# Two small transfers of the ALiBi stage, issued by ScalarE in place of SyncE from quad 10 on

### What is the reference?

```python
x = x + 0.5 * lora_ffn(layernorm(x))
x = x + alibi_attention(layernorm(x))       # the stage of the change
x = x + 0.5 * lora_ffn(layernorm(x))
x = x + 0.5 * swiglu_ffn(layernorm(x))
x = x + wide_attention(layernorm(x))
x = x + 0.5 * swiglu_ffn(layernorm(x))

# alibi_attention
scores = einsum('bqhd,bkhd->bhqk', q, k) * hd ** -0.5 + slopes * positions
attn = softmax(where(causal, scores, -1e9), axis=-1)
out = einsum('bhqk,bkhd->bqhd', attn, v).reshape(B, S, D) @ w_out.T + b_out
```

### Which lines change?

From period 9 on, ACT issues the two transfers right behind the copy that makes their source, after a wait for that copy; SP leaves them out. Periods before 9 stay as they were. The transfers themselves and their semaphores are the same.

```diff
+SHIFT_BY_ACT = 9
...
+        def shifts(engine, n):
+            engine.wait_ge(qd.s_shift, n + 1)
+            for strip in range(2):
+                row = SHIFT + 64 * strip
+                engine.dma_start(qd.qa[n % 4][row:row + 1].rearrange("a p (t c) -> a (p t) c", c=P).bitcast(F32),
+                                 qd.shift[8 * strip:8 * strip + 8, n % 2, :].bitcast(F32)
+                                 ).then_inc(qd.s_shifted[n % 2], 16)
...
-                def shifts(n):
-                    sp.wait_ge(qd.s_shift, n + 1)
-                    ...
@@ the loop of SP
-                    if 0 <= n + 1 < QUADS:
-                        shifts(n + 1)
+                    if 0 <= n + 1 < QUADS and n < SHIFT_BY_ACT:
+                        shifts(sp, n + 1)
@@ the loop of ACT
                         if step == 0 and 0 <= n + 1 < QUADS:
                             shift(n + 1)
+                            if n >= SHIFT_BY_ACT:
+                                shifts(act, n + 1)
```

### What does the profiler show before the change?

How to read it: one execution, slowest core, us unless ns; L and a number is a source line. 1 busy time by engine, 2 the same in 40 slices (tenths; PEclk the granted TensorE clock), 3 DMA queues, 4 the chain that set the end, 5 groups by cost and what they waited for, 6 DMA issues and landing times. The chain is left out here.

```text
span 1591.9 us, 24951 instructions
## 1 busy us (share of the span) xinstructions
PE 1526.4 (96%) x8874; PEld 1259.0 (79%) x8874; DVE 935.5 (59%) x2450; ACT 647.2 (41%) x1299; POOL 305.1 (19%) x336
## 2 busy tenths in 40 slices
PE   6999986889989999999999999999999999999899
PEld 6775442577878888888888988888888888898787
DVE  6757776466365655655656556565565565655652
ACT  2226665322324453443534435445344353443331
POOL 3203443331231120210201202112021020120030
PEclk9999998989999999999999999999999999999999
DMA  3265664222020110110101101011011010110011
GB/s 113 71 177 150 199 187 139 75 53 86 2 66 14 40 54 0 53 33 19 53 1 52 40 13 53 13 40 53 0 53 39 14 53 8 45 40 1 0 60 54
DMA packets 79352, 88.14 MB, mean 55 GB/s; under 512 B 16361, under 2 KB 49393, under 8 KB 79297
## 3 DMA queue, kind: packets, MB, share of 16 engines
q1 hardware_dynamic: 79296, 87.42, 18.7%
HBM read 68.04 MB, written 19.23 MB: 55 GB/s over the span
## 5 line engine op out<-in xcount | busy, mean ns | idle before, releaser
L57 PE MATMUL psum<-xt_hi,first_weights 128*128 128x512 f32 x640 | 255.8, 400 | 2.3 <-DVEq L1953 0.8
L59 PE MATMUL psum<-xt_hi,first_weights 128*128 128x512 f32 x640 | 250.4, 391 | 0.0
L58 PE MATMUL psum<-xt_lo,first_weights 128*128 128x512 f32 x640 | 250.2, 391 | 0.0
L1131 POOL TENSOR_TENSOR wide_wo_lo<-wide_stage_o,wide_wo_hi 128x1024 fp32r<-128x1024 f32 x16 | 38.4, 2402 | 713.9 <-ACT wide_wo_hi L1127 713.9
L57 PE MATMUL psum<-wide_wv_hi,xt_hi 128*128 128x256 f32 x512 | 146.4, 286 | 0.0
L57 PEld LDWEIGHTS psum<-xt_hi,first_weights 128*128 128x128 f32 x640 | 120.5, 188 | 32.0 <-issue 3.7
L58 PE MATMUL psum<-wide_wv_lo,xt_hi 128*128 128x256 f32 x512 | 143.2, 280 | 0.0
L59 PE MATMUL psum<-wide_wv_hi,xt_lo 128*128 128x256 f32 x512 | 142.9, 279 | 0.0
L946 ACT ACTIVATE wide_probs<-wide_probs,wide_shift 128x128 f32<-128x128 f32 (+3 forms) x256 | 141.0, 553 | 4.5 <-DVE wide_shift L937 4.5
L59 PEld LDWEIGHTS psum<-xt_hi,first_weights 128*128 128x128 f32 x640 | 120.4, 188 | 25.7
L987 ACT ACTIVATE wide_pt_hi<-psum 128x1280 fp32r<-128x1280 f32 x64 | 79.4, 1240 | 147.1 <-PE psum L980 147.1
(11 more groups left out here) (319 smaller groups left out, 3445.9 us busy)
## 6 DMA issues: line engine op xcount, KB each, us to landing
nat<-L_attn_wq SPq DMA_DIRECT2D x32, 256.0 KB, 3.1
nat<-L_attn_wkv SPq DMA_DIRECT2D x16, 512.0 KB, 3.8
wide_stage_v<-L_attn_wkv SPq DMA_DIRECT2D x16, 512.0 KB, 3.8
wide_stage_o<-L_attn_wo SPq DMA_DIRECT2D x16, 512.0 KB, 3.6
alibi_ka<-alibi_k_rows SPq DMA_DIRECT2D x32, 200.0 KB
alibi_q_rows<-first_weights SPq DMA_DIRECT2D x24, 256.0 KB, 3.1
alibi_k_rows<-first_weights SPq DMA_DIRECT2D x24, 256.0 KB, 3.3
alibi_qa<-alibi_q_rows SPq DMA_DIRECT2D x32, 192.0 KB
```

The costliest lines, as they stand in the source:

```text
L57: pe.matmul(out, w_hi, x_hi, start=first, stop=False)
L58: pe.matmul(out, w_hi, x_lo, start=False, stop=False)
L59: return pe.matmul(out, w_lo, x_hi, start=False, stop=last)
```

### How fast was the old version?

| | |
|---|---|
| median of 3 runs | 1593.98 us (1588.98 to 1596.77) |
| profiled execution, its time | 1593.63 us |
| its span | 1591.9 us |
| granted TensorE clock, mean | 0.985 |
| busy, of the span | PE 96%, PEld 79%, DVE 59%, ACT 41%, POOL 19% |
| DMA queue q1 | 79296 packets, 87.42 MB, 18.7% of 16 engines |
| 121 to 225 us | PE 99.44 us busy, ACT 65.44, DVE 77.94; granted clock 0.98 |
| 225 to 292 us | PE 51.58 us busy, ACT 39.33, DVE 38.21; granted clock 0.87 |

### What happened to the run time?

The edit hardly moved the run time (+0.48%).

| | before | after |
|---|---|---|
| median | 1592.65 us (20 runs) | 1600.74 us (20 runs) |
| ratio to before | | 1.0048, 95% interval 1.0032 to 1.0064 |
| profiled execution, its span | 1591.9 us | 1600.6 us |
| granted TensorE clock, mean of the profiled execution | 0.985 | 0.977 |
| from the copy of quad 10's row to the last raw copy | 301.59 - 218.86 = 82.73 us | 312.38 - 221.23 = 91.15 us |

The change made the kernel 8 us slower. In the profiled executions the loss lies between the first transfer that ACT issues and the end of the quads: that stretch grew by 8.4 us. What else differs between the two spans was there before the change acts (the copy of quad 10's row starts at 221.23 instead of 218.86, 2.4 us later) or goes the other way behind the stage (2.1 us).

A forecast was written before the change was run, and what follows sets the result against it. The prediction took the loop of ACT's exponentials and PE's scores over two score banks to bound the second half of the ALiBi stage. It summed -8.5 - 3 + 7.4 = -4 us, to 1590 us, range 1584 to 1597.

The forecast's parts named there:

- All four waits for the shift row: Heads of quads, second half of the ALiBi stage: PE's four waits, 10.5 us, go; less 0.5 us each, 8.5 us gained.
- ACT's issue costs 1.4 us a quad on the loop: ACT's exponentials loop: six issues of 1.4 us with nothing to hide them, less 1.0 us hidden in the last: 7.4 us.
- PE's slow stretches come from the waits at the heads: PE after head waits: products take 0.79 us instead of 0.50; 1 us back for each of three longest waits, 3 us.
- The strongest way to the other side: ACT's issues take 2 us or more a pair, other pauses keep TensorE slow: about 1597 us; slower by over 0.5%: 0.06.
- the third step: PE after waits at quads' heads: its slow running goes with the waits, 3 us back for the three longest.

### Why was the prediction wrong?

The forecast was 1590 us, 1584 to 1597, and the time was 1600.74. Two of its three terms held as far as the runs show; the third had the wrong sign.

The main cause of the slowdown is TensorE's clock. ACT's issue opens a pause of 1.0 to 2.2 us on PE behind step 1 of five of the six quads, and behind three of these pauses the granted clock falls to its lower level, 1.2 GHz, and stays there for 10 to 21 us. From 235 to 300 us the granted clock was 0.66 instead of 0.87. When repeated products filled the pauses, down to 0.6 us in two quads and 1.2 us in two, and ACT's issue was left as it was, the ratio to the kernel before went from 1.0048 to 0.9973; with the same filling later in the quad, where the pause stays, it was 1.0047. Placed there, the repetition may cost time of its own, but the clock fell behind the pause in all five quads.

- *All four waits for the shift row (which PE needs at the head of a quad) will go, worth 8.5 us.* They went: 10.5 us of waits of PE before, none after, and at the heads of these four quads PE now waits 1.8 us in all, for ACT. Quad 12 starts 0.14 us behind the last exponentials of quad 11.
- *ACT's issue costs 1.4 us a quad on the loop, 7.4 us in all.* Right in size: 1.29 or 1.30 us for both transfers in five quads and 2.23 us in the first, in the first five in front of exponentials that PE waits for; in the sixth PE had other work. That the two terms nearly cancel, -8.5 + 7.4 = -1.1 us, fits what was measured at a like clock. The stretch from the copy of quad 10's row to the last raw copy took 82.7 us before and 81.6 us in the changed kernel with its pauses filled, both with a granted clock of 0.87 from 235 to 300 us; with the kernel before filled as well it took 81.75 us. With both kernels filled their ratios were 0.9973 and 0.9975. So the change by itself is worth next to nothing; the intervals, a quarter of a per cent to each side, leave open whether it gains 1 us.
- *PE's slow stretches come from the waits at the heads and go with them, 3 us back.* This is the step that failed. It took the slow clock for a follower of those waits alone and did not ask what the pause would do that the issue itself opens. With the waits gone the slow stretches did not end: they grew from 17 to 44 us in the profiled executions. The term was not -3 us but +9.5 us: that is what the same stretch took longer in the changed kernel than in the changed kernel with its pauses filled, 91.15 - 81.61. The slow steps give about the same. A full-speed step of the loop takes 1.62 us (261.85 to 263.47 before) and a slow one 2.56 us (252.97 to 255.53 after), so that a us of slow work costs 0.94 / 2.56 = 0.37 us; for the 27 us that the slow stretches grew by, this is an estimate of 10 us.
- *The strongest way to the other side: ACT's issues take 2 us or more, and other pauses keep the slow stretches, 1597 us.* It named other pauses as the cause, but it rested on the dear issues, of which only the first came (2.23 us), and it let the slow stretches stay instead of grow. It got too small a price and, with 0.06, too small a chance.

The trace of the kernel before already spoke against the third step. The longest slow stretch there began at 235 us, 3 us ahead of the wait that lies in it; the last pauses before it, in the 6 us since a wait of 1.58 us, were of 0.47 and 0.57 us:

```profile
233.38 0.50 PE L2117 MATMUL psum<-alibi_qa,alibi_ka 58*128 58x512 f32 x2 [0.57 <-ACT alibi_probs L1820]
...
235.00 0.64 PE L2117 MATMUL psum<-alibi_qa,alibi_ka 58*128 58x384 f32 x4
...
241.48 0.80 PE L2117 MATMUL psum<-alibi_qa,alibi_ka 58*128 58x512 f32 x2 [3.16 <-DMA alibi_qa<-alibi_shift]
```

And of the three longest waits, which the forecast priced at 1 us of slow work each, the one of 1.58 us was followed by a product at full speed, 0.50 us at 228.57.

How firm this is. The times of single executions follow their mean clock: in 57 executions of the kernel before, the time falls by 0.87 us for each 0.001 of clock (correlation -0.93). The changed kernel's mean clock was lower by 0.0053, worth 4.7 us on that line, of the 7.4 us between the means. The other 2.7 us lie off it and stay open; the changed kernel with its pauses filled lies 0.6 us from the line. That the clock makes most of the loss is shown by the filled kernels. That ACT's pause alone sets it off is not, and neither is its length the whole rule. With SP issuing the row ahead of the fills and no issue on ACT, the kernel took 1593.26 us, ratio 1.0003, and in its profiled execution a wait of 3.77 us for a fill was followed by 46 us of the same slow clock. With one transfer in place of two on ACT (1591.89 us, ratio 1.0007) a pause of only 0.66 us was followed by a slow product, and in the kernel before the clock fell once where the pauses of the last 6 us had been under 0.6 us. Why some executions and some quads keep the clock and others not stays open.

The Trainium skill, page "TensorE: Matmul & The Clock Gate", section "A second HAM failure mode: psum-queue depth-cycling", tells of a kernel in which short idle times between groups of matmuls, as banks are cycled, let the clock swing between its two levels. The traces agree: this loop passes two score banks between PE and ACT, and pauses of 1.45 and 1.43 us (quads 12 and 13 of the changed kernel) were each followed by a product of 0.79 or 0.80 us in place of 0.50.

### What carries over to other kernels?

Before moving an issue onto an engine inside a tight loop, look at what TensorE does in the added gap: if it has nothing to do there, price the gap also at the slow clock for the steps that follow, not only at its own length. Before counting a slow stretch as the work of a wait, look whether it began behind the wait or ahead of it. To tell such a loss from others, fill the gap with repeated products and compare with the same filling elsewhere: here more work in the right place made the kernel 12 us faster.

### What did the runs show of the hardware?

- The first issue of two transfers on ACT took 2.23 us, the later ones 1.29 or 1.30; on SP the same pair took 1.31 to 1.41 us in these quads. One transfer for both strips took ACT 1.44 us the first time and 0.50 to 0.52 us later.
- A pause is not followed by a slow clock every time. In the changed kernel the first one, 2.19 us in quad 9 with a projection behind it, was followed by products at full speed; in the changed kernel with the repeated products placed later, away from the pause, a pause of 2.04 us in the same quad was followed by a product of 0.79 us. Nor does it take a long pause: behind one of 0.66 us, with one transfer on ACT, the product took 0.80 us.
- Work repeated on PE in step 1 made even the kernel before faster, 0.9975 (0.9952 to 0.9998), and its executions lay closer together: 1585 to 1591 us, where the kernel before on the same chip had 1583 to 1601 us.
